# A graph-attention edge weight taken from exponentials per node instead of one exponential per edge

**Profile.** The page is one execution under the profiler, slowest core; times in us unless marked ns, Lnnn a source line. Parts: engine busy times, 40 slices in busy tenths (PEclk is TensorE's granted clock), DMA queues, the critical chain, the costliest instruction groups (busy, mean ns, idle before and its releaser), DMA issues. The chain is left out here.

```text
span 5944.1 us, 84220 instructions
## 1 busy us (share of the span) xinstructions
PE 4268.7 (72%) x21711; PEld 3132.0 (53%) x21712; DVE 3004.5 (51%) x7139; ACT 1522.5 (26%) x3873; POOL 3191.8 (54%) x2956
## 2 busy tenths in 40 slices
PE   4755114777777777777777677899997777777771
PEld 2444113555555555555555444566665666666661
DVE  8988885555555555555555455311113333333337
ACT  4322001222222222222222233211212222222220
POOL 3523005777777777777777500000007777777771
PEclk7977556776777777677777655799995555555555
DMA  2100003333333333333333700111111111111115
GB/s 87 35 17 19 12 4 82 97 97 97 96 97 96 97 97 96 96 97 96 97 97 97 104 17 18 28 39 38 36 43 15 12 11 11 11 11 11 11 11 219
DMA packets 204567, 349.53 MB, mean 59 GB/s; under 512 B 63222, under 2 KB 141003, under 8 KB 204380
## 3 DMA queue, kind: packets, MB, share of 16 engines
q0 software_dynamic: 116768, 251.05, 18.2%
q10 hardware_dynamic: 54266, 48.01, 2.5%
q1 hardware_dynamic: 33474, 49.77, 2.4%
HBM read 300.53 MB, written 48.11 MB: 59 GB/s over the span
## 5 line engine op out<-in xcount | busy, mean ns | idle before, releaser
L936 POOL DMA_INDIRECT slots<-gnn_table,slots x1712 | 1906.4, 1114 | 565.7 <-issue 458.5
L1069 PE MATMUL bank<-slots 128*128 128x260 f32 (+1 forms) x5568 | 1818.9, 486 | 162.9 <-DVE slots L1002 161.8
L936 POOL DMA_INDIRECT slots<-ffn_table,slots x1072 | 1034.4, 965 | 1416.2 <-ACT slots L955 1099.5
L1069 PEld LDWEIGHTS bank<-slots 128*128 128x128 f32 x5568 | 1382.8, 297 | 364.7 <-DVE slots L1002 180.5
L1061 PE MATMUL four_banks<-terms,slots 128*128 x8352 | 889.7, 178 | 621.7 <-ACT slots L948 578.1
L1061 PEld LDWEIGHTS four_banks<-terms,slots 128*128 128x128 bf16 x8352 | 650.0, 101 | 958.8 <-issue 754.5
L946 ACT CAST slots<-slots 128x512 bf16<-128x512 f32 x696 | 429.8, 617 | 1780.0 <-DVE slots L985 1780.0
L993 DVE TENSOR_TENSOR slots<-slots,four_banks 128x32 f32<-128x32 f32 x696 | 130.4, 187 | 1351.3 <-DMA slots<-gnn_table,slots 936.2
L985 DVE TENSOR_TENSOR slots<-iota_n,weights 128x512 f32<-128x512 f32 x696 | 480.3, 690 | 346.7 <-issue 346.6
L948 ACT COPY slots<-four_banks 128x512 bf16<-128x512 bf16 x696 | 407.2, 585 | 810.9 <-PE four_banks L1050 810.9
L1002 DVE TENSOR_TENSOR slots<-slots 128x1040 f32<-128x1040 f32 (+1 forms) x696 | 596.7, 857 | 23.7
(11 more groups left out here) (292 smaller groups left out, 2954.1 us busy)
## 6 DMA issues: line engine op xcount, KB each, us to landing
slots<-gnn_table,slots POOLq DMA_INDIRECT x1712
expert_rows<-slots ACTq DMA_DIRECT2D x48, 512.0 KB, 2.9
wide<-expert_rows SPq DMA_DIRECT2D x12, 2048.0 KB, 11.4
slots<-ffn_table,slots POOLq DMA_INDIRECT x1072, 2.4
gnn_table<-slots SPq DMA_DIRECT2D x49, 130.0 KB, 1.9
phi_q<-slots SPq DMA_DIRECT2D x49, 128.0 KB, 1.7
slots<-phi_q ACTq DMA_DIRECT2D x49, 128.0 KB, 2.1
wide<-in_x ACTq DMA_DIRECT2D x4, 1536.0 KB, 16.5
```

What stands on the lines that cost most here:

```text
L936: eng.indirect_dma_start(out=rows[u][:, t, :], out_offset=None, in_=m.table[g], in_offset=bass.IndirectOffsetOnAxis(ap=slot_index[u][:, t: ...
L1069: last = nc.tensor.matmul(ps_sum[u % 2][t // g.tp], one_hot[u][:, t, :], rows[u][:, t, 0:g.acc], start=t % g.tp == 0, stop=t % g.tp == g.t ...
```

**Starting point.**

| what | value |
|---|---|
| median of 3 runs | 5939.19 us (5933.93 to 5945.04) |
| profiled execution | 5945.87 us, span 5944.1 us |
| PE busy | 4268.7 us (72%) |
| DVE busy | 3004.5 us (51%) |
| ACT busy | 1522.5 us (26%) |
| POOL busy | 3191.8 us (54%) |
| mean granted TensorE clock | 0.681 of full speed |

**Task.**

```python
e = leaky_relu(a_src[src] + a_dst[dst], 0.2)          # per edge and head
ex = exp(e - segment_max(e, dst)[dst])
att = ex / segment_sum(ex, dst)[dst]
out = segment_sum(att[:, :, None] * h[src], dst)
```

**Modification.** The weight is exp(max(a + b, 0.2a + 0.2b)) with a and b from the two ends of the edge. It becomes max(exp(a) exp(b), exp(0.2a) exp(0.2b)). The four kinds of exponentials are taken once per node in a new `least_v_exps`, and VectorE multiplies at the edge where it added. The far path, which is for wide spreads of `v` and isn't taken here, still needs `v` itself, so a table row holds `v` and the two exponentials: 272 words for 268 in the first graph, 32 for 28 in the second.

```diff
-        self.row = self.acc + 2 * H
+        self.row = self.acc + 3 * H
...
# sort_and_project, ScalarE
-            act.wait_ge(v_ready, 1)
+            least_v_exps(act, m, v_ready, least)
+            act.wait_ge(least[4], 1)
             act.dma_start(m.table[GNN].rearrange("(b p) w -> p b w", p=P)[:, :, GNN.acc:], m.v[:, :, :]).then_inc(v_saved, 16)
...
# groups_near, ScalarE
-        def exponentials(k, o):
-            eng.wait_ge(z_ready, k + 1)
-            eng.activation(z[o], z[o], ACT.Exp).then_inc(exp_ready, 1)
...
-            if more(2):
-                exponentials(k + 2, u % 2)
...
-        if g is FFN:
-            eng.wait_ge(loop_ready, 1)
-            eng.activation(m.att[:, :, :], m.att[:, :, :], ACT.Exp).then_inc(loop_exp, 1)
...
# groups_near, VectorE
-            eng.tensor_tensor(z3[o], rows[u][:, :, g.acc:], ps_e[o], ALU.add).then_inc(z_ready, 1)
+            eng.tensor_tensor(z3[o], rows[u][:, :, g.acc + H:], ps_e[o], ALU.mult).then_inc(z_ready, 1)
...
-            eng.wait_ge(exp_ready, k + 1)
+            eng.wait_ge(z_ready, k + 1)
             eng.tensor_tensor(weight[o], z3[o][:, :, 0:H], z3[o][:, :, H:], ALU.max).then_inc(weight_ready, 1)
...
# least_v, VectorE
-    dve.tensor_scalar(m.v[:, :, H:], m.v[:, :, 0:H], SLOPE, None, ALU.mult).then_inc(v_ready, 1)
+    step(dve.tensor_copy(m.v[:, :, H:2 * H], m.v[:, :, 0:H]))
+    dve.tensor_scalar(m.v[:, :, 2 * H:], m.v[:, :, 0:H], SLOPE, None, ALU.mult).then_inc(v_ready, 1)
...
-    step(dve.scalar_tensor_tensor(both[:, :, H:], own, SLOPE, top, ALU.mult, ALU.subtract))
-
+    dve.scalar_tensor_tensor(both[:, :, H:], own, SLOPE, top, ALU.mult, ALU.subtract).then_inc(least[5], 1)
+
+    dve.wait_ge(least[6], 1)
     step(dve.memset(m.terms[:, :, :, :], 0.0))
...
+def least_v_exps(act, m, v_ready, least):
+
+
+    act.wait_ge(v_ready, 1)
+    act.activation(m.v[:, :, H:], m.v[:, :, H:], ACT.Exp).then_inc(least[4], 1)
+    act.wait_ge(least[5], 1)
+    act.activation(m.both[:, :, :], m.both[:, :, :], ACT.Exp).then_inc(least[6], 1)
...
# combine_and_experts, ScalarE, ahead of the experts
+            least_v_exps(act, m, v_ready, least)
             act.sem_inc(gelu_done, FC)
             act.wait_ge(experts_in, 16 * 10)
...
# combine_and_experts, VectorE
+            dve.wait_ge(least[4], 1)
             dve.tensor_copy(table[:, :, FFN.acc:], m.v[:, :, :]).then_inc(table_ready, 1)
```

More of the change, by code:

```diff
@@ L147, in build @@
         m.att = sb("att", [P, NB, 2 * H])
-        m.v = sb("v", [P, NB, 2 * H])
+        m.v = sb("v", [P, NB, 3 * H])
         m.low = sb("low", [P, 2 * H])
@@ L370, in sort_and_project @@
     kvt_ready, kv_made, kv_ready = sem("kvt_ready"), sem("kv_made"), sem("kv_step")
-    least = [sem(f"gnn_least{i}") for i in range(4)]
+    least = [sem(f"gnn_least{i}") for i in range(7)]
     v_ready, v_saved = sem("gnn_v_ready"), sem("gnn_v_saved")
@@ L900, in groups_near @@
     indexed, gathered = n("indexed"), [n(f"gathered{u}") for u in range(U)]
-    one_hot_ready, one_hot_b_ready, turned, one_hot_t_ready, terms_at_edges, z_ready, exp_ready = (n(x) for x in (
-        "one_hot_ready", "one_hot_b_ready", "turned", "one_hot_t_ready", "terms_at_edges", "z_ready", "exp_ready"))
+    one_hot_ready, one_hot_b_ready, turned, one_hot_t_ready, terms_at_edges, z_ready = (n(x) for x in (
+        "one_hot_ready", "one_hot_b_ready", "turned", "one_hot_t_ready", "terms_at_edges", "z_ready"))
     weight_ready, messages_ready, summed, added = (n(x) for x in ("weight_ready", "messages_ready", "summed", "added"))
-    start_step, loop_ready, loop_exp = n("start_step"), n("loop_ready"), n("loop_exp")
+    start_step = n("start_step")
     def loop(eng, group, peel_first=False):
@@ L970, in act @@
         eng.wait_ge(n("decoded"), 2)
-        if g is FFN:
-            eng.wait_ge(loop_ready, 1)
-            eng.activation(m.att[:, :, :], m.att[:, :, :], ACT.Exp).then_inc(loop_exp, 1)
         one_hots(0, 0)
         one_hots(1, 1)
-        exponentials(0, 0)
         one_hots(2, 2)
-        exponentials(1, 1)
         loop(eng, group)
@@ L986, in one_hots, with products @@
                               ALU.is_equal).then_inc(one_hot_ready, 1)
-        def exponents(k, u, arrivals):
+        def products(k, u, arrivals):
             o = u % 2
@@ L1018, in group @@
             if more(2):
-                exponents(k + 2, (u + 2) % U, i + 1 + (u + 2) // U)
+                products(k + 2, (u + 2) % U, i + 1 + (u + 2) // U)
             if more(1):
@@ L1029, in dve @@
             loops = m.att[:, :, :]
-            eng.tensor_tensor(loops, m.both[:, :, :], m.v[:, :, :], ALU.add).then_inc(loop_ready, 1)
+            step(eng.tensor_tensor(loops, m.both[:, :, :], m.v[:, :, H:], ALU.mult))
             step(eng.memset(m.acc_f[:, :, :], 1.0))
@@ L1033, in dve @@
                 step(eng.tensor_copy(own[:, :, h, 0:g.wh], m.h2[:, :, h * g.wh:(h + 1) * g.wh]))
-            eng.wait_ge(loop_exp, 1)
             step(eng.tensor_tensor(loops[:, :, 0:H], loops[:, :, 0:H], loops[:, :, H:], ALU.max))
@@ L1038, in dve @@
         one_hots(1, 1)
-        exponents(0, 0, 1)
+        products(0, 0, 1)
         one_hots(2, 2)
-        exponents(1, 1, 1)
+        products(1, 1, 1)
         messages(0, 0)
@@ L1389, in combine_and_experts @@
         "var_ready", "std_ready", "x2n_ready", "x2n_turned", "x2t_ready", "h_ready", "h_read"))
-    least, v_ready, table_saved, dve_step, table_ready = [sem(f"ffn_least{i}") for i in range(4)], sem("ffn_v_ready"), sem(
+    least, v_ready, table_saved, dve_step, table_ready = [sem(f"ffn_least{i}") for i in range(7)], sem("ffn_v_ready"), sem(
         "table_saved"), sem("c_step"), sem("c_table_ready")
```

**Effect.** Run time stayed within half a per cent, up by 0.21%.

The changed kernel takes 5951.73 us, the kernel before 5939.93 us (medians of 20 runs each): ratio 1.0021, 95% interval 1.0013 to 1.003, some 12 us more. The profiled execution of it took 5949.04 us (span 5947.2).

A forecast was written before the change was run, and what follows sets the result against it. The prediction took both near loops to be set by GpSimd's row gathers; +3 us in the loops, +4 us at the experts and +1 us ahead of the first loop summed to +8 us: 5947 us, range 5928 to 5966.

The forecast's parts named there:

- the case that had 0.32: Whole kernel: the changed kernel is slower by more than 0.2%, chance 0.32.
- The loops are paced by GpSimd's gathers, so the exponential that ScalarE no longer takes is worth nothing: Both near loops: GpSimd sets the pace, so removing ScalarE's exponential, 0.23 us per group, brings nothing.
- A gather issued during VectorE's large multiply is held until that ends: Near loops: such a gather takes 1.49 us, against the second loop's mean of 0.97, held until the multiply is done.
- Longer rows land later and lengthen each hold, +3 us: Near loops: rows 1.5% longer, transfer about 0.5 us, add some 0.007 us to each of 428 groups: 3 us.
- The experts start 4 us later: Experts' first matmul: waits for the second set of exponents, a copy and a 0.53 us exponential, +4 us.
- The store into the first table starts 1 us later: Ahead of the first loop: a copy and an exponential over nodes delay the store into the table, +1 us.
- The other side, rows that are multiples of 64 bytes landing sooner: Near loops: rows land 0.05 us sooner, holds shrink 428 x 0.05 us, time about 5926 us; chance of faster 0.13.

**Why the prediction was right.**

The changed kernel is 12 us slower (ratio 1.0021, interval 1.0013 to 1.003), for the most part because of work that runs once ahead of its stages; nothing was found in the loops that costs. The first gather of the first loop comes 26.02 us behind the last sort step, where it came after 19.63, and the experts' first matmul 7.46 us behind the start of `least_v` (which makes the exponents), where it came after 3.88: 10.0 us together. With rows of the old length, putting the exponents' store into the first table and the experts' release ahead of exponentials that they don't need, and nothing else, took the time from 5960.93 to 5955.19 us, and the two stretches fell by 6.2 us. Taking all the causes away (rows of the old length and the better order) while the products stay in the loops brought these to 20.72 and 4.17 us and the ratio to 1.0008 (0.9999 to 1.0016).

The prediction was 5947 us in a range of 5928 to 5966, with no change beyond 0.2% as the likeliest case (0.55); 5951.73 us was measured, a ratio just beyond 0.2%, the case that had 0.32. The range of 38 us was wide enough for a sum that was 4 us short; that it held doesn't show that each term was right. Point by point:

- *The loops are paced by GpSimd's gathers, so the exponential that ScalarE no longer takes is worth nothing.* It holds. With the exponential alone left out of the kernel before, the ratio is 0.9998 (0.9988 to 1.0008) and the first loop took 2442.38 us for 2442.80. In the changed kernel ScalarE's busy time fell by 116 us, and its waiting for VectorE's one-hot matrices rose by 201 us.
- *A gather issued during VectorE's large multiply is held until that ends.* Two traces agree: issued 0.66 us ahead of the multiply's end a gather took 1.49 us, 0.26 us ahead 1.08 us, and 0.95 us where it met none. The first loop of the kernel before has 628 gathers that took over 1.0 us in this way, 416 beside the multiply and, which the prediction doesn't name, 212 beside the comparison that makes the one-hot matrices; in all, its gathers took 289 us more than 0.945 us each. The Trainium skill ("SBUF — State Buffer", section "SBUF: two separate sides") says that VectorE, for an operation with two inputs from SBUF, and GpSimd, for one that reads SBUF, share a pair of ports that whichever starts first has to itself for its whole instruction. The trace agrees for the gather, which reads its row numbers from SBUF: it is held, by 0.54 us here, beside these two operations, which have two inputs from SBUF, and took 0.94 to 0.95 us beside nine adds with one input from PSUM that had 0.24 to 0.37 us left. It doesn't agree the other way round: the multiply took its 1.24 us in all 411 cases where it started in the course of a gather.
- *Longer rows land later and lengthen each hold, +3 us.* The mechanism is what 20 words did to the first loop: with rows 20 words longer and nothing else it was 10.9 us longer, 0.025 us per group, where the same reckoning gave 0.037, and the growth lay in the held gathers (what all gathers took beyond 0.945 us went from 288.6 to 300.2 us). Scaled to four words that is 2 us. With four words alone it can't be seen: 287.0 us, and a ratio of 1.0005 (0.9995 to 1.0016), for which the store's delay is enough. The transfer of 0.5 us that the term is scaled from was not read from a row.
- *The experts start 4 us later.* 3.58 us, by the path that was named but for its last step: TensorE waits until ScalarE has come to the exponential of `both`, and starts 0.17 us after that has started, not after its 0.53 us.
- *The store into the first table starts 1 us later.* This is the term that was mis-sized: +6.39 us until the first gather. Two things were missed. The new function puts both exponentials ahead of the store in ScalarE's program, so the store waits for VectorE to make `both`, which it doesn't need: it was issued 2.6 us after the exponential of `v` was done. And the store itself got slower: 12.8 us to landing with rows four words longer, 8.7 before, 9.2 when the rows were short again. With the two stretches as measured the sum is +10 us, and +13 with the loops' 3 us, in place of +8.
- *The other side, rows that are multiples of 64 bytes landing sooner.* Not seen. With such rows alone, 272 and 32 words, the ratio was 1.0005, and the first loop's gathers took 287.0 us beyond 0.945 us each for 288.6 before, where 0.05 us a group, as predicted for this case, would take off 21. At the end of the second loop, from the last gather to the use of its rows, it was 4.28 to 4.42 us with rows of 128 bytes (three kernels) and 3.29 to 3.52 with 112 (five): the longer rows landed later.

What stays open: 10.0 of the 12 us are located, with another 2.0 behind the second loop's last gather, half of them the later landing just named; the interval of the ratio leaves the rest undecided. With the better order but the long rows the two stretches fell by 5.3 us in the trace, yet the ratio stayed at 1.0022 (1.0009 to 1.0035), just above what the stretches give (1.0008). No cause for that was found. The trace is of the shortest of that kernel's twelve executions, 7.8 us below their median, so what made the others longer isn't in it; a cost of the long rows together with the products isn't ruled out.

**What to carry to other kernels.**

Where a loop is paced by one engine, moving work off another buys nothing unless that work holds up the pacing engine (here VectorE's large operations do, ScalarE's exponential doesn't), and what the move adds once, ahead of the loop, is paid in full: look at what each stage's first instruction waits for. In an in-order engine a DMA issue placed behind a computation waits for that computation's inputs too; put it right behind what it needs. When an effect is a few microseconds, compare stretches that repeat to a tenth from trace to trace, not the total of two profiles whose loops wander by more.

**What the runs showed of the hardware.**

The store of 6272 short pieces (49 per partition) into the table landed after 8.6 to 9.2 us with pieces of 32 bytes (four kernels), and after 12.2 to 12.8 us with pieces of 48 or of 112 bytes (three kernels): the step isn't in proportion to the bytes. The row length changed with the piece, so which of the two sets it wasn't separated. The second table, written as whole rows off the path, went the other way: 12.0 to 12.5 us with rows of 112 bytes (five kernels), 7.0 to 7.7 us with rows of 128 (three kernels), though more bytes are moved.

A gather of 128 rows took 0.945 us where nothing held it, and 0.30 us passed to the next, with rows of 112 to 1152 bytes alike. If VectorE's 128x1040 multiply or its 128x512 comparison was running 0.12 us after a gather's start, the gather lasted longer by what was left of it from then on: 1.49 us with 0.54 left, 1.08 with 0.14, and to within 0.013 us in nearly all of the 633 such cases in the first loop of the kernel before. An operation that started later in the gather didn't lengthen it.
